# Attention with a mixture of experts: the two groups of products with v of a unit in one place

### What does this kernel compute?

```python
x  = L0_attn_h                                  # (4, 512, 128) f32
xn = _layernorm(x)
# attention: 16 heads of 64, softmax over the 512 keys, all in f32
q, k, v  = xn @ Wq, xn @ Wk, xn @ Wv            # each (4, 512, 16, 64)
scores   = einsum('bind,bjnd->bijn', q, k) / 8
probs    = softmax(scores, axis=2)
attn_vec = einsum('bijn,bjnd->bind', probs, v)
s = layer_norm(xn + attn_vec @ Wo, gamma, beta)
# 8 experts, the best 2 of each token, inner size 352
g = silu(moe(xn))
return x + s * g
```

### What does the change do?

In TensorE's program for a unit, the first half of the products with v of the unit before (key tiles 0 and 1) is taken out of its place between the transposes of step 0 and the scores of step 3, and all four key tiles are done in one call where the second half stood. The wait for the copy of v moves along.

```diff
                     out_project(u - 2, PROJ_BANK[slot], out_weights)
                 transposes(n, A, 0)
-                if from_unit(u, 1):
-                    pe.wait_ge(v_copied, u + 1)
-                    attend(u - 1, nxt, (0, 1))
 
                 scores(n + 3, B, 1, slot, turn)
                 transposes(n + 1, A, 1)
                 if from_unit(u, 1):
-                    attend(u - 1, nxt, (2, 3))
+                    pe.wait_ge(v_copied, u + 1)
+                    attend(u - 1, nxt, range(BT))
                 if is_last(u, 2):
```

### What did one profiled run look like?

The page is one execution under the profiler, slowest core; times in us unless marked ns, Lnnn a source line. Parts: engine busy times, 40 slices in busy tenths (PEclk is TensorE's granted clock), DMA queues, the critical chain, the costliest instruction groups (busy, mean ns, idle before and its releaser), DMA issues.

```text
span 640.2 us, 13375 instructions
## 1 busy us (share of the span) xinstructions
PE 582.7 (91%) x3352; PEld 421.5 (66%) x3353; DVE 460.6 (72%) x986; ACT 355.7 (56%) x832; POOL 287.6 (45%) x502
## 2 busy tenths in 40 slices
PE   3938899999999999999999999999999989999940
PEld 2826567767777776766777777676677557777730
DVE  6675977777878888787778887778778636666615
ACT  2444566666666666666666666666666533333411
POOL 3121444545445454455544445454554505555532
PEclk9967999999999999999999999999999989999975
DMA  6995356655566666655556666666558512112114
GB/s 230 181 236 136 83 150 152 168 135 139 135 149 154 153 154 154 160 153 135 139 135 152 153 155 154 154 154 156 135 139 201 190 42 54 55 54 54 42 59 162
DMA packets 62096, 88.03 MB, mean 138 GB/s; under 512 B 9488, under 2 KB 26768, under 8 KB 61952
## 3 DMA queue, kind: packets, MB, share of 16 engines
q1 hardware_dynamic: 59808, 83.15, 51.8%
q0 software_dynamic: 2272, 4.69, 2.3%
HBM read 12.30 MB, written 8.40 MB: 32 GB/s over the span
## 4 chain that ended last, share of the span: by engine, by line
PE 79%; DVE 6%; DMA 4%; SPq 4%; issue 3%; ACT 1%; POOL 1%; DVEq 0%; POOLq 0%; ACTq 0%
PE bank L1007 17%; PE score L981 10%; PE score L982 9%; PE bank L995 8%; PE extra L995 8%; PE score L1110 6%; PE bank L1017 4%; PE bank L969 4%; SPq L298 2%; PE bank L921 2%; PE bank L923 2%; PE bank L922 2%; PE extra L1127 2%; PE bank L1117 2%; DMA tokens_t<-tokens_t 1%
## 5 line engine op out<-in xcount | busy, mean ns | idle before, releaser
L395 POOL TENSOR_SCALAR probs<-probs,inv_sum 128x512 f32<-128x512 f32 x256 | 174.0, 691 | 239.3 <-DVE inv_sum L751 237.7
L511 ACT ACTIVATE probs<-score,exp_bias 128x512 f32<-128x512 f32 x256 | 173.4, 683 | 49.9 <-DVE exp_bias L745 49.8
L743 DVE TENSOR_REDUCE row_max<-score 128x2 f32<-128x1024 f32 x128 | 156.6, 1223 | 49.4 <-PE score L982 49.2
L521 ACT ACTIVATE late<-bank 128x512 f32<-128x512 f32 x128 | 76.3, 596 | 87.7 <-PE bank L995 87.6
L1007 PE MATMUL bank<-late,v_unit 128*64 128x512 f32 x512 | 123.8, 605 | 0.0
L981 PE MATMUL score<-k_hi_stack,q_stack 128*128 128x512 f32 x256 | 114.8, 448 | 3.5 <-DMA k_lo_stack<-k_lo 3.3
L982 PE MATMUL score<-k_lo_stack,q_stack 128*128 128x512 f32 x256 | 102.6, 401 | 0.0
L764 DVE COPY late<-extra 128x512 f32<-128x512 f32 x128 | 87.4, 683 | 9.4 <-PE extra L995 9.4
L981 PEld LDWEIGHTS score<-k_hi_stack,q_stack 128*128 128x128 f32 x256 | 49.2, 192 | 59.5 <-ACT probs L511 48.3
L995 PE MATMUL extra<-ident,probs 128*128 128x128 f32 x512 | 77.9, 275 | 5.2 <-DVE late L764 5.2
L995 PE MATMUL bank<-ident,probs 128*128 128x128 f32 x512 | 77.9, 275 | 4.8 <-POOL probs L395 3.6
(11 more groups left out here) (131 smaller groups left out, 792.1 us busy)
## 6 DMA issues: line engine op xcount, KB each, us to landing
k_hi_stack<-k_hi SPq DMA_DIRECT2D x128, 128.0 KB, 2.3
k_lo_stack<-k_lo SPq DMA_DIRECT2D x128, 128.0 KB, 2.3
w_unit<-wqk_split SPq DMA_DIRECT2D x32, 256.0 KB, 2.3
tokens_t<-tokens_t SPq DMA_DIRECT2D x32, 256.0 KB, 2.3
q_stack<-q_hi SPq DMA_DIRECT2D x64, 128.0 KB, 2.3
q_stack<-q_lo SPq DMA_DIRECT2D x64, 128.0 KB, 2.4
sorted_rows<-rows SPq DMA_DIRECT2D x4, 650.0 KB, 10.9
rows<-sorted_rows SPq DMA_DIRECT2D x39, 65.0 KB, 1.8
```

The lines of the kernel that those rows point to most:

```text
L395: nc.gpsimd.tensor_scalar(probs[:, kind, it, :], probs[:, kind, it, :], inv_sum[:, kind, it:it + 1], 1.0, ALU.mult, ALU.mult)\
L511: nc.scalar.activation(probs[:, kind, it, :], score[:, it, :], ACT.Exp, bias=exp_bias[:, kind, it:it + 1], scale=SCALE, accum_out=exp_sum[ ...
L521: nc.scalar.activation(probsT[:, slot, kind, :, it * P:(it + 1) * P], tr_bank[0][:].rearrange("p (j i) -> p j i", i=P), ACT.Copy)\
L743: nc.vector.reduce_max(row_max[:, kind, its], score[:, its, :], AX_X).then_inc(max_ready, 1)
```

### How fast was the old version?

| | |
|---|---|
| median of 3 runs | 640.59 us (638.99 to 641.08) |
| profiled execution, its span | 640.2 us |
| TensorE matmuls busy | 582.7 us (91%) |
| TensorE weight loads busy (beside the matmuls) | 421.5 us (66%) |
| VectorE busy | 460.6 us (72%) |
| ScalarE busy | 355.7 us (56%) |
| GpSimd busy | 287.6 us (45%) |
| mean granted TensorE clock, share of full speed | 0.963 |

### What was expected?

TensorE was taken to bound the loop over units; +0.6 us waiting, about +0.05 us restart and −0.2 us saved gave some +0.4 us in 29 units, about 11.5 us over 640.6 us: 652 us, 645 to 657 us in 8 of 10 cases.

### What happened to the run time?

The edit cost 1.5% of the run time.

The changed kernel takes 649.27 us (649.17 to 652.02 in 4 runs) against 640.84 us (638.99 to 642.37) for the kernel before on the same chip: a ratio of 1.0149, interval 1.012 to 1.0177. The profiled execution is one with a span of 650.3 us, where that of before had 640.2 us.

What follows compares the result with a forecast made beforehand.

Steps and rivals of the forecast that it cites:

- TensorE bounds the unit before the change: Loop over units: every piece of the chain of waits across two units is TensorE's, with no gap.
- Merging saves one change-over: TensorE, scores behind products with v: two such places a unit become one, 0.20 us less; the sixteen matmul instructions stay.
- The second transposes come 0.6 us too early for the copy: Transposes refilling `extra`: moved about 2.07 us earlier against 1.47 us of slack, so about 0.6 us of waiting.
- 0.05 us to start again: TensorE after its wait for VectorE's copy of `extra`: about +0.05 us per unit.
- VectorE can't give the copy sooner in its order: VectorE works nearly without pause from its maximum at 319.29 us to that copy, the sum into z directly ahead.
- The path: Unit's end after the change: first scores, VectorE's row of work, four transposes, then eight products with v.
- The way to the other side: VectorE's work slides forward with the scores, only 0.20 us saved 31 times: 634.4 us; faster by over 0.3% given 0.12.
- The sum, +0.4 us in 29 units, 11.5 us: Per unit +0.6 us waiting, about +0.05 us restart, −0.2 us saved; 29 of 31 units, about 11.5 us over 640.6 us.

### Why was the prediction right?

Forecast: 652 us, slower, because one of VectorE's copies would come too late. Measured: 649.27 us against 640.84 us, a ratio of 1.0149.

The main cause, shown by an experiment. The change lets TensorE reach the transposes into the PSUM bank `extra` about 2 us sooner, and VectorE has not yet emptied that bank: its copy ends at 320.56 us, the transposes could have started at 319.94 us and start at 320.71 us, 0.77 us late; the units looked at agree to a few hundredths. VectorE's row of work up to that copy now holds TensorE up: a unit takes about 14.95 us, where it took 14.51 us. With that copy put ahead of the sum into z on VectorE, and nothing else changed but a wait that this needs, the merged kernel takes 634.56 us, 1.0% less than the kernel before; the same exchange without the merging takes 641.53 us, a ratio of 0.9998.

Step by step:

- *TensorE bounds the unit before the change.* Right. Its matmuls stood with no gap in the stretch looked at, and a unit took 14.51 to 14.55 us. It was nearer to a second limit than the forecast said: 0.7 us more work for VectorE (v copied twice) in the kernel before made it 652.45 us, through another copy of the same bank with only 0.48 us to spare.
- *Merging saves one change-over (going from products with v to scores), 0.20 us a unit, and the sixteen products take as long as before.* Right in kind, too small. Taking the waits out (14.95 − 0.77 us with the change, 14.35 − 0.17 us with the copy put ahead) leaves 14.18 us both times, some 0.33 us under the 14.51 us of before. The forecast counted only the longer first score product behind a group, 0.43 against 0.23 us. The way in costs too: from the start of the transposes into `extra` to the next products there are 0.53 us when these are products with v (326.31 to 326.84 us before), 0.36 us when they are scores (320.92 to 321.28 us). On the chain of waits sixteen products in one group take 3.58 us, in two groups 2 × 1.87 = 3.74 us. The Trainium skill, "TensorEngine Tiling (Array Packing)", section Key Properties, says that changing the tiling mode drains TensorE. The trace is in line with it: products with v use 64 columns of the array at a time, scores and transposes 128, and both directions show the extra time; that the drain is the reason was not tried by itself.
- *The second transposes come 0.6 us too early for the copy.* Right place, sized at 0.6 us plus 0.05 us to start again, measured 0.77 us. The parts are the end of the copy (0.62 us behind the time at which TensorE could have started) and 0.14 us from there to the first transpose; for the 0.05 us the forecast had no row.
- *VectorE can't give the copy sooner in its order.* Right: the chain of waits runs through VectorE's list from the second maximum of the unit to that copy, and one more copy of 0.69 us in that list (v copied twice, the merged kernel otherwise the same) lengthened the unit by 0.68 us (671.66 us in all). The path was told with two slips that the sum does not use: VectorE's stretch starts behind the second scores of the unit, not the first, and all sixteen products with v follow the four transposes, not eight.
- *The way to the other side: only the saving remains, 634.4 us.* It did not come by itself. Putting the copy ahead of the sum into z gave 634.56 us; that the two figures meet is partly luck, for that kernel saves 0.33 us a unit and still waits 0.17 us.
- *The sum, +0.4 us in 29 units, 11.5 us.* The forecast's own terms make 0.45 us a unit, 13.1 us in 29 units; it rounded them down. The errors in the two terms nearly cancel, which is luck: +0.77 − 0.33 = +0.44 us, in 29 units 12.8 us (the trace after shows 0.59 to 0.64 us of idle time ahead of these transposes in 29 units). The profiled spans differ by 10.1 us, the medians by 8.4 us. Up to the start of the last products with v the two profiles differ by 522.47 − 510.18 = 12.3 us. Behind it the kernel after is 2.2 us shorter: 640.2 − 510.18 = 130.0 us before, 650.3 − 522.47 = 127.8 us after. Of that, 1.2 us are the way to the first expert tile (5.13 against 3.95 us), where a transfer landed sooner, and 1.1 us are from there to the first products of the third tile (6.92 against 5.80 us), where the granted clock of the kernel before was lower. The step from 10.1 to 8.4 us is a matter of the runs: the three runs of the kernel after that were not profiled lie 2.7 to 2.9 us under the profiled one, and what makes that difference stays open.

The Trainium skill, "Perfetto Trace Analysis", section Optimization Strategy, says that the same bubble repeating on the engine that should be saturated can mean too little SBUF or PSUM for the next tile. This case shows such a bubble: 0.6 us of idle time before the same instruction, 14 times in 200 us, on one bank of 2 KiB a partition that has no second copy. More PSUM was not needed to shrink it, since the order of two VectorE instructions took the delay from 0.77 to 0.17 us; a second bank for `extra` was not tried.

### What carries over to other kernels?

Before work is taken out from between two uses of a single buffer, look up when the buffer is emptied: the removed work was the time in which that happened. The slack of the one copy that the move meets (1.47 us, against 2.07 us of moving) gave the sign, and the cure was to put this copy ahead of an instruction that nobody waits for, a sum into an accumulator. Count the slack to the moment at which the waiting engine can start: behind each of these copies 0.14 us more passed before the transposes started. And an engine has as many slacks as it has waits behind it; a second use of the same bank had 0.48 us where this one had 1.47 us.

### What did the runs show of the hardware?

Going from products of 128 columns into a group of products of 64 columns and out again cost some 0.33 us: with two groups merged into one, a unit without its waits went from 14.51 to 14.18 us. The longer first score product behind a group, 0.43 against 0.23 us, is only a part of it.

From the end of VectorE's copy to the first transpose that waited for it 0.14 us passed, with the change (320.57 to 320.71 us) as with v copied twice in it (316.15 to 316.29 us).

TensorE's clock differed between the two profiles around the first expert tiles. In the kernel before TensorE stood idle for 1.48 us ahead of the first expert tile and was busy for 1.75 of 4 us around it; the granted clock was 0.60 in the stretch that followed. In the kernel after the idle time there was 0.30 us, and the clock stayed at 1.00. First the stretches of the kernel before, then those of after, each from the last products with v into the first expert tiles (stretch: its length, busy time and instructions of TensorE matmuls, its weight loads, VectorE, ScalarE, GpSimd, then the granted clock, the share of the DMA engines and GB/s):

```profile
514.00:518.00 4.00, 1.75 (x6) 1.14 (x7) 0.72 (x4) 2.19 (x3) 0.18 (x1) 0.97 0.35 83
518.00:522.00 4.00, 4.00 (x16) 3.14 (x15) 1.58 (x5) 0.48 (x2) 0.00 (x0) 0.60 0.08 17
522.00:530.00 8.00, 8.00 (x49) 6.28 (x48) 4.13 (x14) 3.35 (x7) 2.36 (x4) 1.00 0.18 50
```

```profile
526.00:530.00 4.00, 2.76 (x17) 2.08 (x16) 1.25 (x5) 2.34 (x3) 0.18 (x1) 1.00 0.35 86
530.00:534.00 4.00, 3.73 (x19) 2.46 (x18) 2.23 (x7) 1.42 (x3) 0.00 (x0) 1.00 0.09 22
```

A mean of 0.60 is most of the stretch at 1.2 GHz, the lower of the two levels; the last projection took 1.91 us in it, against 1.05 us at the full 2.4 GHz after the change. That the longer pause made the clock fall is not shown. With the two groups kept and VectorE's copy put ahead of the sum into z, the idle time there was 0.63 us and the clock fell too (0.76 from 513 to 517 us, 0.81 from 517 to 521 us, the last projection again 1.91 us); with the two groups kept and v copied twice it was 0.77 us, and the clock stayed at 1.00. It is one place in one execution of each kernel, so it bears on about a microsecond of the comparison of the two profiles and on nothing in the units, where the clock reads 1.00 in both.
